# The last four groups of the cross-attention: their chunk join and the order of every engine's work

## The diff under test

- The join of the last four groups now copies chunk 3's product out of PSUM beside the other three, multiplies all four parts in one DVE operation, and adds them in two POOL operations instead of three. For the last set of heads the factors are transposed without the inverted sum, the parts are added first, and the inverted sum multiplies the result.
- PE, ACT and DVE have their order over groups 12 to 15 written out by hand, with another split of the copies between ACT and DVE. The lowest value of chunk 3 is started from the lowest of the three chunks ahead of it, so that one small DVE operation per group goes away.
- The residual is added by DVE in two halves instead of by a PE product, and bo is added to it in group 10 instead of in group 12. The output projection is done in two halves.
- The transposes of x stand behind the first keys' last column block instead of ahead of it.
- The second layer norm's statistics of the four quarters are gathered by one PE product instead of two.
- The up weights (w13) lie in memory with each of their two halves contiguous. The load of the second biases waits for the transposes of x1.

```diff
...
-AHEAD = (12, 13, 14)
...
+BIAS_AT = 10
...
+LAST_USES = [
+    ("V", 3, 3), ("T", 12, 0), ("T", 12, 1), ("T", 12, 2), ("T", 12, 3), ("T", 13, 0), ("T", 13, 1), ("T", 13, 2),
+    ("T", 13, 3), ("J", 0), ("T", 14, 0), ("T", 14, 1), ("T", 14, 2), ("T", 14, 3), ("J", 1), ("T", 15, 0),
+    ("T", 15, 1), ("T", 15, 2), ("J", 2), ("T", 15, 3)]
+
+ACT_COPIES = (
+    (12, 0), (12, 1), (12, 3), (13, 1), (13, 2), (13, 3), (14, 1), (14, 3), (15, 0), (15, 2), (15, 3))
...
-    for g in range(GROUPS):
-        order += [("J", g - LAST - 2)] if g > LAST + 1 else []
+    for g in range(LAST):
         order += [("V",) + tile for tile in VALUES_AT.get(g, ())]
-        order += [("T", g, 0), ("T", g, 1)]
-        order += [("J", IC - 2)] if g == GROUPS - 1 else []
-        if g in KEYS_AT:
-            order.append(("K",) + KEYS_AT[g])
-        order += [("T", g, 2), ("T", g, 3)]
-    return order + [("J", IC - 1)]
+        order += [("T", g, 0), ("T", g, 1), ("K",) + KEYS_AT[g], ("T", g, 2), ("T", g, 3)]
+    return order + LAST_USES
...
         return False
-    return use[1] == GROUPS - 1 or use[2] in ((1, 3) if use[1] not in KEYS_AT else (1, 2, 3))
+    return use[1:] in ACT_COPIES if use[1] >= LAST else use[2] in (1, 2, 3)
...
+
+
+        def v_home(c):
+            return (c + 1) % 2
+
+        def part(c):
+            return (c + 1) % NCH
...
                 for k in ks:
-                    sp.dma_start(w_up[e % SLOTS][:, k], w13[e][:, k]).then_inc(w13_in[e % SLOTS], 16)
+                    sp.dma_start(w_up[e % SLOTS][:, k], w13[e, k]).then_inc(w13_in[e % SLOTS], 16)
...
             sp.dma_start(up_bias[:, :], eb).then_inc(bias1_in, 16)
+            sp.wait_ge(x1T_mm, 2)
             sp.dma_start(b2s[0:NE, :], eb2).then_inc(b2_in, 16)
...
+                        nc.gpsimd.tensor_copy(groups[n * OWN:(n + 1) * OWN, m * OWN:(m + 1) * OWN],
+                                              ident[n * OWN:(n + 1) * OWN, n * OWN:(n + 1) * OWN]).then_inc(groups_made, 1)
...
+            def own_quarters():
+                nc.gpsimd.memset(own_quarter[:, :, :], 0.0).then_inc(own_quarter_made, 1)
+                pool.wait_ge(own_quarter_made, 1)
+                for n in range(QUARTERS):
+                    nc.gpsimd.memset(own_quarter[n * OWN:(n + 1) * OWN, n, :], 1.0).then_inc(own_quarter_made, 1)
+
+            def sum_of(j):
                 heads = heads_of(j)
...
+            def factors(j):
+                heads = heads_of(j)
                 pool.wait_ge(rden_made, j + 1)
...
+                nc.gpsimd.tensor_tensor(
+                    spread(j).rearrange("p (c h d) -> p c h d", c=NCH, h=HPC), each_row(fac, heads, NCH),
+                    rden[:, heads].unsqueeze(1).unsqueeze(3).to_broadcast([P, NCH, HPC, HD]), ALU.mult).then_inc(fac_made, 1)
...
+            def last_factors():
+                j = IC - 1
+                wait_full(pool, ("J", 0))
+                pool.wait_ge(fac_exp, IC)
+                nc.gpsimd.tensor_copy(spread(j)[:, 0:3 * P].rearrange("p (c h d) -> p c h d", c=3, h=HPC),
+                                      each_row(fac, heads_of(j), 3)).then_inc(fac_made, 1)
...
+                wait_out(pool, ("J", j))
+                nc.gpsimd.tensor_tensor(oraw[:, 0:2, j, :], oraw[:, 0:2, j, :], oraw[:, 2:4, j, :],
+                                        ALU.add).then_inc(sum_step, 1)
+                pool.wait_ge(sum_step, j + 1)
+                nc.gpsimd.tensor_tensor(aT[:, j, :], oraw[:, 0, j, :], oraw[:, 1, j, :], ALU.add).then_inc(a_early, 1)
...
             all_masked()
+            sum_of(0)
             factors(0)
+            sum_of(1)
             factors(1)
+            sum_of(2)
+            factors(2)
             sums(0)
-            factors(2)
+            last_factors()
             sums(1)
             sums(2)
             pool.wait_ge(a_late, 1)
...

             def first_keys():
                 for ic in range(IC):
-                    if ic == IC - 1:
-                        transpose_x()
                     pe.wait_ge(first_c, ic + 1)
...
+                if g > LAST:
+                    pe.wait_ge(o3_out, g - LAST)
                 for t in range(KTC):
                     for h in range(HPC):
...
@@ -659,25 +709,38 @@
                 pe.wait_ge(fac_made, j + 1)
                 wait_free(pe, use)
                 for c in range(NCH):
-                    mm = nc.tensor.transpose(shared(use)[:, c * T:(c + 1) * T], v[:, 0, j, c * T:(c + 1) * T], ident[:, :])
+                    mm = nc.tensor.transpose(shared(use)[:, part(c) * T:(part(c) + 1) * T],
+                                             spread(j)[:, c * P:(c + 1) * P], ident[:, :])
                 mm.then_inc(ring_mm, 1)


-            def residual_x():
-                pe.wait_ge(bo_added, 1)
+            def spread_last():
                 pe.wait_ge(low_made, HEADS)
-                nc.tensor.matmul(S[:, 3, :], ident[:, :], x1[:, :], start=True, stop=False).then_inc(residual_mm, 1)
-
-            def output_projection(ic):
+                pe.wait_ge(fac_made, IC)
+                for c in range(NCH - 1):
+                    mm = nc.tensor.transpose(last_j[:, c * T:(c + 1) * T], spread(IC - 1)[:, c * P:(c + 1) * P], ident[:, :])
+                mm.then_inc(last_j_mm, 1)
+
...
+                pe.wait_ge(low_made, HEADS)
+                pe.wait_ge(rden_made, IC)
+                nc.tensor.transpose(last_r, spread(IC - 1)[:, 3 * P:], ident[:, :]).then_inc(last_r_mm, 1)
+
+
+            def output_projection(ic, halves_of=(0, 1)):
                 if ic == 0:
                     pe.wait_ge(late_w[0], 16)
+                    pe.wait_ge(low_made, HEADS)
                 if ic < IC - 1:
                     pe.wait_ge(a_early, ic + 1)
                 else:
                     pe.wait_ge(a_late, 1)
-                mm = nc.tensor.matmul(S[:, 3, :], aT[:, ic, :], wo_x[:, ic, :], start=False, stop=(ic == IC - 1))
-                if ic == IC - 1:
-                    mm.then_inc(oproj_mm, 1)
+                for half in halves_of:
+                    mm = nc.tensor.matmul(x1_bank(half), aT[:, ic, :], wo_x[:, ic, half * 2 * P:(half + 1) * 2 * P],
+                                          start=(ic == 0), stop=(ic == IC - 1))
+                    if ic == IC - 1:
+                        mm.then_inc(oproj_mm, 1)

...
@@ -690,35 +753,58 @@
                 nc.tensor.matmul(O[:, 0:P], ident[:, :], ident[:, :], start=True, stop=True)

             first_keys()
+            transpose_x()
             project_values(0, 0)
             project_queries()
             project_values(0, 1)
-            for g in range(GROUPS):
-                if g - 1 not in AHEAD:
-                    scores(g)
-                if g > LAST + 1:
-                    spread_factors(g - LAST - 2)
+            for g in range(LAST):
+                scores(g)
                 if g > 0:
                     times_v(g - 1)
                 for tile in VALUES_AT.get(g, ()):
                     project_values(*tile)
                 transposes(g, 0)
                 transposes(g, 1)
-                if g in AHEAD:
-                    scores(g + 1)
-                if g == GROUPS - 1:
-                    residual_x()
-                    spread_factors(IC - 2)
-                if g in KEYS_AT:
-                    project_keys(*KEYS_AT[g])
+                project_keys(*KEYS_AT[g])
                 transposes(g, 2)
                 transposes(g, 3)
+            scores(12)
+            times_v(11)
+            project_values(3, 3)
+            transposes(12, 0)
+            scores(13)
+            transposes(12, 1)
+            transposes(12, 2)
+            transposes(12, 3)
+            transposes(13, 0)
+            times_v(12)
+            transposes(13, 1)
+            scores(14)
+            transposes(13, 2)
+            transposes(13, 3)
+            spread_factors(0)
+            times_v(13)
+            transposes(14, 0)
+            scores(15)
+            transposes(14, 1)
+            transposes(14, 2)
+            transposes(14, 3)
+            spread_factors(1)
+            transposes(15, 0)
+            times_v(14)
+            transposes(15, 1)
+            transposes(15, 2)
+            spread_factors(2)
+            transposes(15, 3)
             output_projection(0)
-            spread_factors(IC - 1)
-            pe.wait_ge(part_made, IC - 1)
-            times_v(GROUPS - 1)
-            for ic in range(1, IC):
-                output_projection(ic)
+            spread_last()
+            times_v(15)
+            spread_last_inverted()
+            output_projection(1)
+            output_projection(2, (0,))
+            output_projection(3, (0,))
+            output_projection(2, (1,))
+            output_projection(3, (1,))

             def transpose_x1():
...
-            def own_means():
+            def own_statistics():
+
                 pe.wait_ge(groups_made, QUARTERS * (QUARTERS + 1))
```

(252 more changed lines are left out.)

97 lines of the change are left out of this document (28 added, 69 removed).

## The program it belongs to

```python
x = x + xattn(layernorm(x), ctx_1024, mask)      # 16 heads of 32, 2048 keys, softmax over all of them
x = x + attn(layernorm(x))                       # causal self-attention over the 128 rows
x = x + ffn(layernorm(x))                        # 8 experts, top 2, and a shared expert
...
logit = jnp.where(m, -jnp.inf, jnp.einsum('bhqd,bhkd->bhqk', q, k))
weights = jax.nn.softmax(logit, axis=-1)
out = jnp.einsum('bhqk,bhkd->bhqd', weights, v)
return out.transpose(0, 2, 1, 3).reshape(B, Sq, DIM) @ wo.T + bo
```

## Baseline

| | before |
|---|---|
| time, median of 3 | 226.83 us |
| time of the profiled execution | 225.56 us |
| its span, slowest core | 223.4 us |
| spans of the 8 cores | 221.0 to 223.4 us |
| busy: PE / DVE / ACT / POOL | 215.3 / 122.1 / 112.5 / 32.1 us |
| granted TensorE clock | 1.000 on every core |
| read from memory | 43.56 MB, mean 195 GB/s over the span |
| largest shares of the chain that ended last | PE 79%, DMA 12%, DVE 4% |
| DVE copy of a transposed head out of PSUM (L1208), mean | 682 ns |
| ACT copy of the same (L1036), mean | 587 ns |

### One profiled run, no edit

The page is one execution under the profiler, slowest core; times in us unless marked ns, Lnnn a source line. Parts: engine busy times, 40 slices in busy tenths (PEclk is TensorE's granted clock), DMA queues, the critical chain, the costliest instruction groups (busy, mean ns, idle before and its releaser), DMA issues.

```text
span 223.4 us, 4954 instructions; the slowest of 8 cores (221.0 to 223.4 us)
## 1 busy us (share of the span) xinstructions
PE 215.3 (96%) x1944; PEld 156.1 (70%) x1944; DVE 122.1 (55%) x303; ACT 112.5 (50%) x260; POOL 32.1 (14%) x64
## 2 busy tenths in 40 slices
PE   7989999999999999999999999998999998999985
PEld 7868878778787877878777787876665775432332
DVE  0678373646637474473646537478995544531232
ACT  3455581728466463754836346277784444611120
POOL 1000090002140000406700000012454000000000
PEclk9999999999999999999999999999999999999999
DMA  6899069999930593000078000089989999999900
GB/s 139 282 321 331 26 172 274 324 333 343 334 155 0 169 239 158 0 3 0 4 147 276 4 0 3 0 254 329 318 257 305 309 329 333 337 345 345 331 23 15
DMA packets 8153, 43.95 MB, mean 197 GB/s; under 512 B 921, under 2 KB 1177, under 8 KB 3394
## 3 DMA queue, kind: packets, MB, share of 16 engines
q1 hardware_dynamic: 7554, 42.58, 59.3%
q10 hardware_dynamic: 576, 1.05, 1.7%
HBM read 43.56 MB, written 0.07 MB: 195 GB/s over the span
## 4 chain that ended last, share of the span: by engine, by line
PE 79%; DMA 12%; DVE 4%; issue 1%; SPq 1%; ACT 1%; POOL 0%; DVEq 0%
PE TP L544 37%; PE TP L636 12%; DMA w_slot<-w 7%; PE O L652 6%; PE S L626 6%; DMA craw<-ctx 4%; PE TP L550 3%; PE O L685 2%; DVE prob L1200 2%; PE S L678 2%; PE S L874 2%; PE TP L762 2%; PE O L910 1%; PE S L567 1%; PE S L890 1%
## 5 line engine op out<-in xcount | busy, mean ns | idle before, releaser
L1028 ACT ACTIVATE prob<-prob,nmx 128x512 f32<-128x512 f32 x64 | 45.5, 713 | 12.3 <-DVE nmx L1200 12.1
L1036 ACT COPY pt<-TP 128x512 f32<-128x512 f32 x46 | 25.6, 587 | 47.5 <-PE TP L636 47.3
L1200 DVE CUSTOM_DVE_ANT_0 prob<-S,masked 128x512 f32<-128x512 f32 x64 | 40.6, 687 | 3.7 <-PE S L626 3.7
L636 PE MATMUL TP<-ident,prob 128*128 128x128 f32 x256 | 33.7, 274 | 0.1
L636 PEld LDWEIGHTS TP<-ident,prob 128*128 128x128 f32 x256 | 29.3, 140 | 5.3 <-issue 1.6
L470 POOL TENSOR_TENSOR c_lo<-craw,c_hi 128x512 fp32r<-128x512 f32 x12 | 15.2, 1295 | 87.6 <-ACT c_hi L984 87.6
L544 PE MATMUL TP<-wv_hi,c_hi 128*128 128x512 f32 x64 | 26.6, 416 | 0.0
L1187 DVE TENSOR_SCALAR k_hi<-TP,small 128x512 fp32r<-128x512 f32 x12 | 9.0, 751 | 30.5 <-PE TP L544 30.5
L544 PE MATMUL TP<-wv_lo,c_hi 128*128 128x512 f32 x64 | 25.1, 392 | 0.0
L544 PE MATMUL TP<-wv_hi,c_lo 128*128 128x512 f32 x64 | 25.1, 392 | 0.0
L1181 DVE TENSOR_TENSOR v<-TP,v_bias 128x512 f32<-128x512 f32 x16 | 11.1, 691 | 19.2 <-PE TP L544 19.2
(11 more groups left out here) (213 smaller groups left out, 298.2 us busy)
## 6 DMA issues: line engine op xcount, KB each, us to landing
w_slot<-w SPq DMA_DIRECT2D x10, 1024.0 KB, 13.2
w_up<-w SPq DMA_DIRECT2D x10, 1024.0 KB, 12.5
w_down<-w SPq DMA_DIRECT2D x7, 1024.0 KB, 12.4
craw<-ctxT SPq DMA_DIRECT2D x3, 1024.0 KB, 11.9
up_bias<-eb SPq DMA_DIRECT2D x1, 1152.0 KB, 14.3
craw<-ctx SPq DMA_DIRECT2D x4, 256.0 KB, 6.9
wk_raw<-xwk ACTq DMA_DIRECT2D x4, 256.0 KB, 7.7
wv_raw<-xwv SPq DMA_DIRECT2D x4, 256.0 KB, 10.0
```

The costliest lines, as they stand in the source:

```text
L636: mm = nc.tensor.transpose(shared(use)[:, t * P:(t + 1) * P], home(h)[:, t * P:(t + 1) * P], ident[:, :])
L1028: nc.scalar.activation(home(h), home(h), ACT.Exp, bias=nmx[:, c, head:head + 1], scale=-1.0, accum_out=den[:, c, head:head + 1]).then_inc( ...
L1036: out_done(use, nc.scalar.copy(pt[:, h].rearrange("p t q -> p (t q)"), shared(use)))
L1200: nc.vector.tensor_tensor_reduce(home(h), S[:, h, :], masked[:, c % 2], 1.0, HUGE, ALU.add, ALU.min, nmx[:, c, head:head + 1]).then_inc(lo ...
```

## Timing with the edit

New time over old: 0.9936, so faster.

| | before | after |
|---|---|---|
| time, median of 20 runs each | 226.68 us | 225.31 us |
| ratio, 95% interval | | 0.9936 (0.9914 to 0.9958) |
| measured again later: median of 24 and 12 runs | 226.36 us | 225.41 us |
| its ratio, 95% interval | | 0.9961 (0.9931 to 0.9990) |
| the profiled execution's own time | 225.56 us | 225.15 us |

What follows compares the result with a forecast made beforehand. The prediction took the stream of expert weights, ending with the last load, to bound the kernel. From 226.8 us it took 0.8 for the start and 1.3 for the dip, giving 224.7 us, range 223.0 to 226.5.

Steps and rivals of the forecast that it cites:

- the start of the kernel: Before x's first transposes, PE idled 0.89 us for the layer norm; keys now fill it, counted as 0.8 us.
- a dip in the stream of weights: From 165.1 to 173.3 us, 265 GB/s against 330 loses 1.6 us; closing most of it gives 1.0 to 1.5 us.
- The compute ahead of the experts: Halved projection and single statistics product save 1 us or so behind the dip, where the saturated queue swallows it.
- The end is set by the weights: At the kernel's end, the last expert's weight load sets the time, and what follows that load is fixed.
- the 16.28 us of the last load: Time the last expert's weight load takes from its issue at 198.11 us, before the change.
- ACT becomes the limit: Last four groups: ACT takes DVE's copies; scores read 1.5 us earlier, last product only about 0.5 us earlier.
- The halved projection saves compute: Output projection, behind the dip: with the single statistics product it saves 1 us or so, swallowed by the queue.
- The contiguous w13: Memory layout of the up weights, counted as nothing.

## Afterwards

### Why the prediction was right in its number and wrong in its reasons

The forecast was 224.7 us (223.0 to 226.5), faster. Measured were 225.3 and 225.4 us, a gain of 1.2 us on the mean core where 2.1 us were forecast. The 2.1 us were made of 0.8 us for the start of the kernel and 1.3 us for a dip in the stream of weights. The first brought nothing. Of the second, the runs leave room for at most about 0.7 us. The compute ahead of the experts, which was put at nothing because the queue would swallow it, carried at least 0.4 us. That the time still lay in the range is in this sense luck.

**The main cause of the measured gain.** The last four groups' work ends 1.8 us earlier, and with it the experts' first product comes 1.7 us earlier (eight-core mean 194.3 instead of 196.0 us). The end hangs on that product in two ways: it releases the last four loads of weights, and from it to the store TensorE needs 23.8 us if nothing waits. Before the change this floor was 196.0 + 23.8 = 219.8 us, and a mean core stored its result at 221.0 us (mean span 222.99 less the 1.95 us that lie outside the store in the profile), 1.2 us later. After the change the floor is 218.1 us and the mean core stores at 219.9 us, 1.8 us later. Of the 1.7 us of compute, about 1.2 reached the end and the rest became a longer wait for the last weights. These are estimates from pooled spans and one profile of each.

Two comparisons of runs stand behind it. First, with 1 MB less of weights to load, 3.1 us of the stream's time, the mean core took 222.14 us in the kernel before and 220.52 us in the changed one: where the stream is relieved, the change is worth 1.62 us (standard error 0.22), nearly all of the 1.7 us. Second, that relief alone gained the kernel before only 0.72 us (standard error 0.19), less than the 1.16 us of the change. So at least the rest, 0.4 us (standard error 0.2), needs the earlier compute.

How much of the other 0.7 us the stream gained on its own stays open. Putting back the later release of the w_down loads (the experts' second weights) in the changed kernel cost only 0.2 us (0.18, standard error 0.14). For the w_up 4 load (an expert's first weights), released 0.9 us earlier, no run put it back; the bytes moved from 163 to 173 us give an estimate of about 0.2 us. The new order of the up weights in memory was not run alone either.

Point by point:

- *The end is set by the weights, and what compute saves behind the dip is swallowed.* The first half is right for both kernels: in both profiles, on every core, the store comes 7.1 us after the last load lands. The second half is right for the changed kernel at the margin: with the old statistics of the second layer norm put back, compute was 0.5 us later and the time no longer (mean core 221.68 against 221.83 us), while with 1 MB less of weights it fell by 1.8 us. Where the clock was 0.85 and PE ended the chain, the same statistics cost 0.44 us. But the step is wrong for the kernel before. It took the 16.28 us of the last load as a bound that compute could not touch, though compute releases that load: with 3.1 us less in the queue ahead it still landed 17.0 to 17.2 us after its group's release on three of four cores (17.3 on the mean with all loads). PE's own wait for it was 1.0 us on core 6 and 0.4 us on the mean core. The stream and compute were within about a microsecond of each other.
- *The dip between 165 and 173 us is the lever, 1.0 to 1.5 us.* The dip did close in busy share (0.84 to 0.99), but the rate rose only from 265 to 280 GB/s, not to 330, and with the release of w_down put back by 1.5 us the kernel still ran at 225.29 us. When those loads were then issued, at 169.94 us on the mean, about 0.8 MB of the loads ahead had still to come (an estimate: 8.46 MB issued since 143 us, 7.65 MB moved), so the queue hardly missed them.
- *The start gives 0.8 us.* It gave nothing. With the transposes of x alone moved, in the kernel before, it measured 248.08 against 248.24 us where the clock was 0.85, and in the full-clock profiles chunk 3's last value tile moved by 0.06 us. The gap of 0.89 us was read from the slowest core only; six of the eight cores did not have it.
- *ACT becomes the limit: scores read 1.5 us earlier, the last product only 0.5 us.* Mis-sized on both sides, 0.9 and 1.8 us. ACT is indeed nearly full (3.93 of 4.00 us from 161.1 to 165.1 us on core 4), but the copies it got did not hold up the last product.
- *The halved projection saves compute.* Nothing of it is seen: from the last product to the queries it takes 7.65 us instead of 7.05. That stretch also holds the last join of the chunks, so the projection's own share is not shown.
- *The contiguous w13 (the up weights) counts as nothing.* It was not run alone. From 195 to 205 us the eight cores move 334 to 347 GB/s before and 337 to 346 after. From 173 to 195 us the mean is 326 before and 328 and 331 in two profiles after, which over 22 us is 0.1 to 0.3 us. So a small gain from it is neither shown nor ruled out.

The Trainium skill, HBM Reference, Specifications (TRN2), gives about 358 GB/s for each core when both cores of a pair stream. The 334 to 347 GB/s that every core moves here from 195 to 205 us, with all eight at work, agree with a ceiling of that kind.

### What to carry to other kernels

- When the chain that ended last goes through a long transfer, read how long the engine behind it really waited, on every core, and what released the transfer. Here the wait was 0.4 us on the mean core, so compute was a second limit close behind, and the transfer itself was released by compute. A cut in either gains only until the other takes over.
- Read a gap on all cores before it is counted: here one was 0.89 us on the slowest core and absent on six of eight.
- To learn which of two limits holds, relieve one by an amount that is surely larger than the distance between them, in both kernels. The same megabyte was worth 0.7 us before and 1.3 us after, and the change was worth 1.6 us without that megabyte and 1.2 us with it.

### What the runs showed of the hardware that was not expected

**DVE held up by POOL.** After the change, small DVE operations between SBUF tiles are slow while a POOL operation runs. Timeline of core 4, first POOL, then DVE; and two additions of DVE of the kernel before (core 6), that have the same 128x128 shape:

```profile
164.44 0.73 POOL L556 TENSOR_TENSOR values<-values 128x256 f32<-128x256 f32 x1
...
166.64 0.73 POOL L556 TENSOR_TENSOR values<-values 128x256 f32<-128x256 f32 x1
...
168.13 0.73 POOL L556 TENSOR_TENSOR values<-values 128x256 f32<-128x256 f32 x1 [0.23 <-DVE values L1335]
168.94 0.46 POOL L559 TENSOR_TENSOR aT<-values 128x128 f32<-128x128 f32 x1
```

```profile
164.53 0.68 DVE L1324 TENSOR_TENSOR fac<-nmx 128x16 f32<-128x16 f32 x1
...
166.72 0.73 DVE L1355 COPY values<-rden 128x128 f32<-128x128 f32 x1
...
168.55 0.46 DVE L1364 TENSOR_TENSOR values<-values 128x128 f32<-128x128 f32 x1
169.04 0.50 DVE L1366 TENSOR_TENSOR values<-values 128x128 f32<-128x128 f32 x1
```

```profile
170.23 0.28 DVE L1257 TENSOR_TENSOR oraw<-oraw 128x128 f32<-128x128 f32 x1
170.55 0.29 DVE L1259 TENSOR_TENSOR oraw<-oraw 128x128 f32<-128x128 f32 x1
```

A DVE operation of 16 elements takes 0.68 us and ends at 165.21, 0.04 us after POOL's ends (the other three of its line take 0.17 to 0.18 us); the next is a copy of 0.73 us over POOL's from 166.64 to 167.37; the two additions take 0.46 and 0.50 us beside POOL, and two of the same shape in the kernel before take 0.28 and 0.29 us with POOL idle. The Trainium skill, SBUF — State Buffer, section "SBUF: two separate sides", says that DVE and GpSimd take their shared port pair as an exclusive lock for a whole instruction, for a DVE operation with two SBUF inputs against a GpSimd operation that reads SBUF among others. The trace agrees for the three operations with two such inputs: they end 0.04, 0.15 and 0.14 us after the POOL operation beside them. For the copy, which has one input, no run shows what it takes alone. The last two additions stand in the chain that ended last, about 0.4 us over what they take alone. This is part of the 0.6 us that the stretch after the last product lost; no run took POOL's additions away, so the share is read, not shown.

**A lowest value that starts from a tile.** The operation that masks a head's scores and takes their lowest value took longer once its start was a column of a tile instead of a constant. From the page of after, the costliest groups (count, busy us, mean ns, idle before), chunks 0 to 2 with the constant and chunk 3 with the tile:

```profile
L1310 DVE CUSTOM_DVE_ANT_0 prob<-S,masked 128x512 f32<-128x512 f32 x48 | 30.3, 687 | 2.7 <-PE S L674 2.7
...
L1310 DVE CUSTOM_DVE_ANT_0 prob<-S,masked,low 128x512 f32<-128x512 f32 x16 | 11.3, 744 | 1.5 <-PE S L674 1.5
```

That is 57 ns each, 0.9 us of DVE over 16 heads, for an operation of 0.16 us per group that it saves. It is not chunk 3 that makes it slow: in the kernel before, with the constant there too, the 13 of core 6 after 147.6 us have a median of 685 ns, against 748 ns for the 13 of core 4 after the change.
